# Four graph layers in one kernel: both last-layer pieces moved behind block 1 of a stripe, and ScalarE's sum of block 0 ahead of block 2

## The chip, the cores and the metric

The kernel runs on one core of one Trainium2 chip. The metric is the device time of one execution in microseconds (us), here the median of several runs. The profile is that of one execution.

## What is computed

Eight graphs of 2048 nodes with 64 features each, `adj` with 2048 x 2048 fp32 entries per graph, go through four layers, each followed by a residual and a layer norm. Cut to what matters here:

```python
# layer 0: symmetric, gated, degree-normalised adjacency
Ws = 0.5 * (W + jnp.swapaxes(W, -1, -2));  A = jax.nn.sigmoid(U @ U.T)
K = Ws * A[None]
d = jax.lax.rsqrt(jnp.maximum(K.sum(axis=-1), EPS))
y0 = w_scale * jnp.einsum('bnm,bmc->bnc', K * d[:, :, None] * d[:, None, :], x)
# layer 1: three times relu(adj @ (h @ W + b)), then h @ Wout + bout
# layer 2: einsum('bmn,bmo->bno', adj, x @ weight) + bias
# layer 3, the last:
y = jnp.matmul(adj, x) + x
y = jnp.matmul(y, weight) + bias        # then row norm, batch norm, mask, relu
```

## The kernel before

One core runs five engines, each with its own instruction list written out by hand; semaphores tie them together. The graphs come one after another.

**Stripes, blocks, units.** Layer 0 goes through a graph in 16 stripes (`i`) of 128 columns of `adj`, each in four blocks (`q`) of 512 entries. For a block TensorE runs a *unit* (`unit`, lines 450 and 453): four fp32 transposes of a column block from `col_ring` into one of two PSUM buffers `turn`, then one bf16 matmul for the gate into `uu`. Blocks 0 and 2 use buffer 0, blocks 1 and 3 buffer 1 (`q % 2`), so a unit waits for `at_lo` of the block two before it, and for its column block from DMA (`col_in`).

**What the other engines do with a block.** ScalarE (`head`, lines 814 and 817) copies `turn` to fp16 (`at`, the high part) and makes the sigmoid `gate`. VectorE (`unit`, lines 1039, 1040, 1045) adds the row block to `turn` (this is `K` before the gate, in `k_slot`, which is part of the tile `pair`), then takes the low part `turn - at`, which frees the buffer (`at_lo`), and for blocks 1 and 3 multiplies by the gate and sums up. For blocks 0 and 2 GpSimd multiplies (`k_even`, line 1472) and ScalarE sums the result (`k_sum`, line 823). When a stripe's sums are there, VectorE makes the degree, GpSimd `d` and `v` (line 1485), and TensorE adds the stripe's *K product* to `acc` (`k_pair`, line 461, two fp32 matmuls of 64 output rows each, which show as four records).

**The merged stage.** In graphs 1 to 7 the last layer of the graph before is worked off in the same loop (`layers_3_and_0`). Its product `adj @ x` reads the fp16 copy `at` of the old graph, stripe by stripe, just before layer 0 of the new graph overwrites it. One stripe of it has two *pieces* (`at_product` with q = 0 and 1, line 563), six fp16 matmuls each into the two banks of `acc` that the K product does not use. The pieces of stripe i + 2 stand in stripe i, so stripes 14 and 15 have none. The product of `x` itself (`add_x`, line 601) stands behind stripes 1 and 2. Graph 0 has the same loop without pieces (`two_stripes`).

**What sets the order.** Every engine runs its list in order; nothing is reordered. TensorE's order in a stripe of before is unit 0, K product, unit 1, piece, unit 2, piece, unit 3, K product. ScalarE's is in `pair_of_stripes`: blocks 1 and 2, the sum of block 0, block 3, block 0 of the next stripe, the sum of block 2. In the last two stripes it also evacuates the finished last-layer product (`evacuate`, line 879). SyncE issues the loads of the next stripe: a column block when the old one has been turned (line 348), a row half behind blocks 0 and 2 (line 354).

Of the kernel before, what the change touches and what calls it, by code (L numbers as in the profile page):

```python
# [33 lines left out]
T = N // P  # L34
TP = T // 2
# [7 lines left out]
KP = Q // 2  # L43
# [7 lines left out]
def build(nc, x_in, adj, mask_in, ut, wscale, w0, w1, w2, wout, l2w, l3w, b0, b1, b2, bout, l2b, l3b,  # L51
          gamma, beta, ident_in, fold_in, pick_in, out):
    ctx = ExitStack()
    with ctx:
# [387 lines left out]
        def _(pe):  # L442
# [115 lines left out]
            def x_pair(i, q, home, first=False, last=False):  # L558

                for n, (part_, h) in enumerate(((0, 0), (0, 1), (1, 0))):  # L560
                    for g in range(2):
                        c = (q + g * KP) * W
                        mm = nc.tensor.matmul(acc[g * C:(g + 1) * C, home, :], xs[:, i, part_ * C:(part_ + 1) * C],  # L563
                                              at[:, h, i, c:c + W], start=(first and n == 0), stop=(last and n == 2))
                return mm
# [21 lines left out]
            def at_product(i, q):  # L587

                mm = x_pair(i, q, KP + q, first=(i == 0), last=(i == T - 1))
                if q == KP - 1:  # L590
                    mm.then_inc(at_used, 1)
                elif i == T - 1:
                    mm.then_inc(prod, 1)
# [32 lines left out]
            def layers_3_and_0(b):  # L626

                unit(b, 0, 0)
                unit(b, 0, 1)
                pe.wait_ge(e_sum, b * 2 * EPI)  # L630
                fill(acc[:, 0, :], 16)
                pe.wait_ge(x_lo, b * 4 - 1 + OPEN)
                for i in range(2):
                    for q in range(KP):
                        at_product(i, q)
                for i in range(T):
                    n, s = b * T + i, i % 2
                    for q in range(Q):
                        if i > 0 or q > 1:
                            unit(b, i, q)  # L640
                        if q == 0 and i > 1:
                            k_pair(n - 2, s, 1, first=(i == 2))
                        elif q in (1, 2) and i + 2 < T:
                            at_product(i + 2, q - 1)
                        elif q == Q - 1 and i > 0:
                            k_pair(n - 1, 1 - s, 0, first=(i == 1))
                    if i == 1:
                        pe.wait_ge(x_lo, b * 4 + OPEN)
                    if i in (1, 2):
                        add_x(i - 1)  # L650
# [156 lines left out]
        def _(act):  # L807
            def head(b, i, q):

                n = b * T + i  # L810
                act.wait_ge(turned[q], n + 1 + OPEN)
                if q == 0:
                    act.wait_ge(at_used, n + 1)
                nc.scalar.activation(at_q(0, i, q), turn[:, q % 2, :], ACT.Copy).then_inc(at_hi[q], 1)  # L814
                act.wait_ge(uu_done[q], n + 1)
                act.wait_ge(k_done[(q + 2) % Q], n + int(q >= 2) + OPEN)
                nc.scalar.activation(gate[:, q % 2, :], uu[:, q % 2, :], ACT.Sigmoid).then_inc(gated[q], 1)  # L817

            def k_sum(n, s, q):

                act.wait_ge(k_done[q], n + 1 + OPEN)
                k = k_slot[:, s, q * W:(q + 1) * W]
                nc.scalar.activation(k, k, ACT.Copy, accum_out=part[:, s, q:q + 1]).then_inc(k_summed, 1)  # L823

            def pair_of_stripes(b, jj, last, with_y=False):

                for s in range(2):
                    i = jj * 2 + s
                    head(b, i, 1)
                    head(b, i, 2)  # L830
                    if with_y:
                        evacuate(b - 1, 3, s)
                    k_sum(b * T + i, s, 0)
                    head(b, i, 3)
                    if not (last and s == 1):
                        head(b, i + 1, 0)
                    k_sum(b * T + i, s, 2)

            def squares(b, e, h):
                act.wait_ge(e_sum, b * 2 * EPI + 2 * e + h + 1)  # L840
# [69 lines left out]

            def layers_0_to_2(b, with_stats=False):
                if with_stats:
                    head(b, 0, 0)
                    with act.Fori(0, TP - 1) as jj:
                        pair_of_stripes(b, jj, False)
                else:
                    with act.Fori(2, TP - 1) as jj:
                        pair_of_stripes(b, jj, False)
                pair_of_stripes(b, TP - 1, True, with_y=with_stats)
                nc.scalar.activation(warm[:, :], ones[:, 0:1], ACT.Sqrt)  # L920
                for c in range(KP):
                    evacuate(b, 0, c)
# [60 lines left out]
                nc.scalar.activation(rounded[lr], k_slot[:, lr, :], ACT.Copy).then_inc(u_rounded, 1)  # L983
            act.wait_ge(consts_in, N_CONSTS * 16)
            nc.scalar.activation(ident16[:, :], ident[:, :], ACT.Copy).then_inc(const_made, 1)
            head(0, 0, 0)
            pair_of_stripes(0, 0, True)
            act.wait_ge(u_step, W0_STEP)
            for h in range(2):
                act.dma_start(w0s[(h + 1) * C - 1:(h + 1) * C, :], b0.rearrange("(a h) -> a h", a=1)).then_inc(b0_in, 16)  # L990
            head(0, 2, 0)
            pair_of_stripes(0, 1, False)
            layers_0_to_2(0)
            with act.Fori(1, B) as b:
                layers_0_to_2(b, True)
# [607 lines left out]
```

## Time and profile before

| | |
|---|---|
| device time, median of 3 runs | 2369.55 us (2366.19 to 2370.52) |
| the profiled execution | 2378.62 us, span 2376.8 us |
| TensorE busy | 93% of the span |
| VectorE, ScalarE, GpSimd busy | 53%, 42%, 25% |
| merged stage's regular stripes | about 328 to 403 us for graph 1, and so in graphs 2 to 7 |

A row of the order of time has the start, the duration, the engine, the line and operation, what is written from what, and how many instructions it merges; square brackets hold the idle time of the engine before it and what ended that. PE is TensorE's matmul side, PEld its weight loads, DVE is VectorE, ACT ScalarE, POOL GpSimd, SPq SyncE's queue. Ends of matmuls are modelled: the start of the next one is the better mark.

### The profile page before, as it was taken

The page shows a single profiled execution, that of the slowest core. Times are in us where ns is not written, and L with a number is a line of the kernel's source. Part 1 is how long each engine was busy: PE and PEld are TensorE (multiplying, and loading weights), DVE is VectorE, ACT ScalarE, POOL GpSimd, SP SyncE. Part 2 cuts the span into 40 slices and gives each one's busy share as a digit, 9 for nine tenths or more (in the row PEclk, how much of TensorE's full clock was granted, in tenths as well). Part 3 has the DMA queues.
Part 4 walks back from the last instruction along what each step waited for, and adds up shares of the span by engine and source line. Part 5 has one row for each costly group of instructions (what it writes and reads, how often), then busy time and mean ns, then how long its engine had stood idle before and what let it go on. Part 6 is the DMA issues. An engine that isn't in the chain of part 4 may idle for free.

```text
span 2376.8 us, 42103 instructions
## 1 busy us (share of the span) xinstructions
PE 2213.4 (93%) x13154; PEld 1040.1 (44%) x13154; DVE 1268.7 (53%) x2653; ACT 988.4 (42%) x2097; POOL 593.5 (25%) x588
## 2 busy tenths in 40 slices
PE   4889999999999989999999999999999998999986
PEld 2344444453445434454444534444344543445354
DVE  7951189422982159721795129932498115962147
ACT  5831068212761047510673117711376104841036
POOL 2510034200532024400342004420154002530014
PEclk9999999999999999999999999999999999999998
DMA  8920689018970289414991178801895038931531
GB/s 237 321 102 18 242 261 294 36 45 296 301 236 27 106 291 304 149 45 170 293 305 65 45 272 280 280 27 67 294 303 187 31 136 284 310 116 45 211 144 72
DMA packets 337731, 430.43 MB, mean 181 GB/s; under 512 B 17234, under 2 KB 280404, under 8 KB 323156
## 3 DMA queue, kind: packets, MB, share of 16 engines
q1 hardware_dynamic: 335056, 419.79, 52.8%
q10 hardware_dynamic: 2564, 8.92, 1.1%
q8 instruction: 99, 1.62, 0.3%
q14 instruction: 12, 0.10, 0.0%
HBM read 416.58 MB, written 12.06 MB: 180 GB/s over the span
## 4 chain that ended last, share of the span: by engine, by line
PE 77%; DVE 8%; DMA 5%; issue 5%; ACT 3%; POOL 1%; SPq 0%; ACTq 0%; POOLq 0%; DVEq 0%
PE acc L563 14%; PE side L450 10%; PE acc L518 9%; PE acc L519 9%; PE acc L520 9%; PE acc L461 8%; PE acc L581 6%; DMA col_ring<-adj 3%; PE side L453 3%; PE side L508 2%; DVE at L1040 2%; ACT gate L817 1%; PE acc L607 1%; PE side L468 1%; DVE pair L1039 1%
## 5 line engine op out<-in xcount | busy, mean ns | idle before, releaser
L1472 POOL TENSOR_TENSOR pair<-pair,gate 128x512 f32<-128x512 f32 x256 | 326.3, 1275 | 604.4 <-DVE pair L1039 576.6
L450 PE MATMUL side<-ident,col_ring 128*128 128x128 f32 x2048 | 336.1, 287 | 91.5 <-DVE at L1040 50.3
L563 PE MATMUL acc<-at,xs 128*64 128x512 f16 x3072 | 385.8, 392 | 18.7 <-DVE xs L1144 14.8
L518 PE MATMUL acc<-at,pair 128*128 128x512 f16 (+1 forms) x1024 | 388.4, 379 | 0.0
L519 PE MATMUL acc<-at,pair 128*128 128x512 f16 (+1 forms) x1024 | 388.1, 379 | 0.0
L520 PE MATMUL acc<-at,pair 128*128 128x512 f16 (+1 forms) x1024 | 388.1, 379 | 0.0
L450 PEld LDWEIGHTS side<-ident,col_ring 128*128 128x128 f32 x2048 | 216.7, 142 | 376.7 <-issue 239.6
L814 ACT ACTIVATE at<-side 128x512 f32 (+1 forms) x512 | 306.0, 598 | 179.0 <-PE side L450 159.8
L1040 DVE TENSOR_TENSOR at<-side,at 128x512 f32 (+1 forms) x512 | 349.8, 683 | 0.0
L817 ACT ACTIVATE gate<-side 128x512 f32<-128x512 f32 x512 | 305.1, 596 | 0.1
L461 PE MATMUL acc<-pair,v 128*64 128x512 f32 x1024 | 274.1, 619 | 7.3 <-POOL v L1485 7.3
L887 ACT ACTIVATE ht<-acc 128x512 f32<-128x512 f32 x64 | 38.2, 597 | 559.3 <-PE acc L520 559.3
L563 PEld LDWEIGHTS acc<-at,xs 128*64 128x64 f16 x3072 | 161.1, 112 | 210.9 <-issue 84.1
L1230 DVE TENSOR_TENSOR rows<-side,bias 128x512 f32<-128x512 f32 x64 | 44.1, 689 | 371.7 <-PE side L508 371.7
L1509 POOL TENSOR_TENSOR xs<-x,cbias 128x1024 f32<-128x1024 f32 x8 | 18.9, 2364 | 763.1 <-DVE x L1132 763.1
L1091 DVE TENSOR_TENSOR rows<-side,mask 128x512 f32<-128x512 f32 x16 | 11.1, 692 | 350.0 <-PE side L468 350.0
L453 PE MATMUL side<-ur,ul 128*128 128x512 bf16 x512 | 195.6, 382 | 0.0
L1039 DVE TENSOR_TENSOR pair<-row_ring,side 128x512 f32<-128x512 f32 x256 | 175.4, 685 | 30.3 <-ACT at L814 23.6
L1039 DVE TENSOR_TENSOR pair<-ht,side 128x512 f32<-128x512 f32 x256 | 175.4, 685 | 19.6 <-ACT at L814 14.6
L1045 DVE SCALAR_TENSOR_TENSOR pair<-pair,gate 128x512 f32<-128x512 f32 x256 | 174.9, 683 | 0.0
L823 ACT ACTIVATE pair<-pair 128x512 f32<-128x512 f32 x256 | 161.9, 633 | 2.8 <-POOL pair L1472 2.3
L518 PEld LDWEIGHTS acc<-at,pair 128*128 128x128 f16 (+1 forms) x1024 | 100.6, 98 | 134.7 <-issue 22.3
(182 smaller groups left out, 2189.8 us busy)
## 6 DMA issues: line engine op xcount, KB each, us to landing
col_ring<-adj SPq DMA_DIRECT2D x512, 256.0 KB, 4.8
row_ring<-adj SPq DMA_DIRECT2D x128, 512.0 KB, 5.4
ht<-adj SPq DMA_DIRECT2D x128, 512.0 KB, 5.5
pair<-adj SPq DMA_DIRECT2D x40, 1024.0 KB, 6.4
row_ring<-adj SPq DMA_DIRECT2D x32, 1024.0 KB, 5.4
col_ring<-adj SPq DMA_DIRECT2D x24, 1024.0 KB, 6.7
ht<-adj SPq DMA_DIRECT2D x16, 1024.0 KB, 6.5
xs<-adj SPq DMA_DIRECT2D x16, 512.0 KB, 4.6
```

What stands on the lines that cost most here:

```text
L450: mm = nc.tensor.transpose(turn[:, q % 2, t * P:(t + 1) * P], col_ring[:, q, t, :], ident[:, :])
L453: nc.tensor.matmul(uu[:, q % 2, :], ul[:, bass.ds(i * P, P)], ur[:, q * W:(q + 1) * W], start=True, stop=True).then_inc(uu_done[q], 1)
L461: mm = nc.tensor.matmul(acc[g * C:(g + 1) * C, q, :], v[:, s, :], k_slot[:, s, c:c + W], start=first, stop=last)
L518: nc.tensor.matmul(out_c, hi, at_q(0, j, c), start=start, stop=False)
L519: nc.tensor.matmul(out_c, hi, at_q(1, j, c), start=False, stop=False)
L520: return nc.tensor.matmul(out_c, lo, at_q(0, j, c), start=False, stop=stop)
L563: mm = nc.tensor.matmul(acc[g * C:(g + 1) * C, home, :], xs[:, i, part_ * C:(part_ + 1) * C], at[:, h, i, c:c + W], start=(first and n == ...
L814: nc.scalar.activation(at_q(0, i, q), turn[:, q % 2, :], ACT.Copy).then_inc(at_hi[q], 1)
L817: nc.scalar.activation(gate[:, q % 2, :], uu[:, q % 2, :], ACT.Sigmoid).then_inc(gated[q], 1)
L1039: nc.vector.tensor_tensor(k, row_slot(s)[:, q * W:(q + 1) * W], turn[:, q % 2, :], ALU.add).then_inc(row_used[q], 1)
L1040: nc.vector.tensor_tensor(at_q(1, i, q), turn[:, q % 2, :], at_q(0, i, q), ALU.subtract)\
L1472: nc.gpsimd.tensor_tensor(k, k, gate[:, 0, :], ALU.mult).then_inc(k_done[q], 1)
```

## The change

Two lists are written in another order; no operation is added or taken away. Line numbers of the changed kernel are 1 to 3 higher from line 671 on.

```diff
@@ TensorE, layers_3_and_0, in stripe i behind unit q
                         if q == 0 and i > 1:
                             k_pair(n - 2, s, 1, first=(i == 2))
-                        elif q in (1, 2) and i + 2 < T:
-                            at_product(i + 2, q - 1)
+                        elif q == 1 and i + 2 < T:
+                            for k in range(KP):
+                                at_product(i + 2, k)
                         elif q == Q - 1 and i > 0:
                             k_pair(n - 1, 1 - s, 0, first=(i == 1))
@@ ScalarE
-            def pair_of_stripes(b, jj, last, with_y=False):
+            def pair_of_stripes(b, jj, start=False, last=False, with_y=False):
                 for s in range(2):
                     i = jj * 2 + s
+                    head(b, i, 0)
+                    if not (start and s == 0):
+                        k_sum(b * T + i - 1, 1 - s, 2)
                     head(b, i, 1)
-                    head(b, i, 2)
                     if with_y:
                         evacuate(b - 1, 3, s)
                     k_sum(b * T + i, s, 0)
+                    head(b, i, 2)
                     head(b, i, 3)
-                    if not (last and s == 1):
-                        head(b, i + 1, 0)
-                    k_sum(b * T + i, s, 2)
+                if last:
+                    k_sum(b * T + i, 1, 2)
```

The callers follow: ScalarE's first pair of a graph stands ahead of the loop, which now runs from pair 1, and the calls of `head(b, 0, 0)` ahead of it fall away.

On TensorE, in the merged stage, one stripe of before (unit 1 waits for `at_lo3`, unit 2 for `at_lo0`, unit 3 for `at_lo1`, the next unit 0 for `at_lo2`):

```order
593 L450 MATMUL side<-ident,col_ring 128x128 [waits at_lo3,col_in1]
594 L450 MATMUL side<-ident,col_ring 128x128 x3
595 L453 MATMUL side<-ur,ul 128x512 [waits gated3]
596 L563 MATMUL acc<-at,xs 64x512 x6
597 L450 MATMUL side<-ident,col_ring 128x128 [waits at_lo0,col_in2]
598 L450 MATMUL side<-ident,col_ring 128x128 x3
599 L453 MATMUL side<-ur,ul 128x512 [waits gated0]
600 L563 MATMUL acc<-at,xs 64x512 x6
601 L450 MATMUL side<-ident,col_ring 128x128 [waits at_lo1,col_in3]
602 L450 MATMUL side<-ident,col_ring 128x128 x3
603 L453 MATMUL side<-ur,ul 128x512 [waits gated1]
604 L461 MATMUL acc<-pair,v 64x512 [waits v_done]
```

And the same place of the changed kernel, on to the next unit 0:

```order
589 L450 MATMUL side<-ident,col_ring 128x128 [waits at_lo3,col_in1]
590 L450 MATMUL side<-ident,col_ring 128x128 x3
591 L453 MATMUL side<-ur,ul 128x512 [waits gated3]
592 L563 MATMUL acc<-at,xs 64x512 x12
593 L450 MATMUL side<-ident,col_ring 128x128 [waits at_lo0,col_in2]
595 L453 MATMUL side<-ur,ul 128x512 [waits gated0]
596 L450 MATMUL side<-ident,col_ring 128x128 [waits at_lo1,col_in3]
598 L453 MATMUL side<-ur,ul 128x512 [waits gated1]
599 L461 MATMUL acc<-pair,v 64x512 [waits v_done]
601 L450 MATMUL side<-ident,col_ring 128x128 [waits at_lo2,col_in0]
```

The second piece moved from behind unit 2 to behind the first piece: between unit 1 and unit 2 stand 12 matmuls, between unit 2 and unit 3 none.

On ScalarE, one stripe in layer 0 of before, from block 1 on (L814 copies a block, L817 makes its gate, L823 sums):

```order
97 L814 ACTIVATE at<-side 128x512 [waits turned1]
98 L817 ACTIVATE gate<-side 128x512 [waits k_done3,uu_done1]
99 L814 ACTIVATE at<-side 128x512 [waits turned2]
100 L817 ACTIVATE gate<-side 128x512 [waits k_done0,uu_done2]
101 L823 ACTIVATE pair,part<-pair 128x512 [waits k_done0]
102 L814 ACTIVATE at<-side 128x512 [waits turned3]
```

And of the changed kernel:

```order
96 L815 ACTIVATE at<-side 128x512 [waits turned1]
97 L818 ACTIVATE gate<-side 128x512 [waits k_done3,uu_done1]
98 L824 ACTIVATE pair,part<-pair 128x512 [waits k_done0]
99 L815 ACTIVATE at<-side 128x512 [waits turned2]
100 L818 ACTIVATE gate<-side 128x512 [waits k_done0,uu_done2]
101 L815 ACTIVATE at<-side 128x512 [waits turned3]
```

The sum that waits for GpSimd's block 0 (`k_done0`) moved from behind block 2 to ahead of it. The sum of block 2 stays behind block 0 of the next stripe.

## Rows read from the trace of the kernel before

**Rows 1.** The page: busy time of each engine.
```profile
PE 2213.4 (93%) x13154; PEld 1040.1 (44%) x13154; DVE 1268.7 (53%) x2653; ACT 988.4 (42%) x2097; POOL 593.5 (25%) x588
```

**Rows 2.** Stretches (PE, PEld, DVE, ACT, POOL, granted clock, DMA share, GB/s): merged stage, graph 0's loop.
```profile
331.00:402.00 71.00, 71.00 (x425) 30.00 (x426) 67.23 (x149) 57.34 (x128) 35.36 (x43) 1.00 0.97 308
...
56.00:122.00 66.00, 54.12 (x285) 23.67 (x284) 63.78 (x142) 56.12 (x123) 34.03 (x42) 1.00 1.02 321
```

**Rows 3.** Order of time, TensorE and one row of VectorE, merged stage of graph 1.
```profile
328.52 0.66 PE L450 MATMUL side<-ident,col_ring 128*128 128x128 f32 x4
...
358.19 0.84 PE L563 MATMUL acc<-at,xs 128*64 128x512 f16 x6
358.96 0.66 PE L450 MATMUL side<-ident,col_ring 128*128 128x128 f32 x4
...
360.53 0.66 PE L450 MATMUL side<-ident,col_ring 128*128 128x128 f32 x4
...
360.67 0.68 DVE L1039 TENSOR_TENSOR pair<-ht,side 128x512 f32<-128x512 f32 x1
...
361.33 1.08 PE L461 MATMUL acc<-pair,v 128*64 128x512 f32 x4
...
362.34 0.66 PE L450 MATMUL side<-ident,col_ring 128*128 128x128 f32 x4
...
402.93 0.66 PE L450 MATMUL side<-ident,col_ring 128*128 128x128 f32 x4
```

**Rows 4.** Order of time, all engines, loop of graph 0 (units 1, 2 and 3).
```profile
80.73 0.42 PEld L450 LDWEIGHTS side<-ident,col_ring 128*128 128x128 f32 x4 [0.81 <-issue]
...
87.24 0.42 PEld L450 LDWEIGHTS side<-ident,col_ring 128*128 128x128 f32 x4 [0.81 <-issue]
...
87.63 0.68 DVE L1040 TENSOR_TENSOR at<-side,at 128x512 f32 x1
...
87.79 1.27 POOL L1472 TENSOR_TENSOR pair<-pair,gate 128x512 f32<-128x512 f32 x1 [1.73 <-DVE pair L1039]
88.03 0.60 ACT L814 ACTIVATE at<-side 128x512 f32 x1
...
88.37 0.42 PEld L450 LDWEIGHTS side<-ident,col_ring 128*128 128x128 f32 x4 [0.64 <-DVE at L1040]
...
88.71 0.69 DVE L1039 TENSOR_TENSOR pair<-ht,side 128x512 f32<-128x512 f32 x1
...
89.32 0.68 DVE L1040 TENSOR_TENSOR at<-side,at 128x512 f32 x1
...
90.12 0.42 PEld L450 LDWEIGHTS side<-ident,col_ring 128*128 128x128 f32 x4 [1.27 <-DMA col_ring<-adj]
...
90.53 0.68 DVE L1039 TENSOR_TENSOR pair<-ht,side 128x512 f32<-128x512 f32 x1
```

**Rows 5.** Order of time, the start of graph 1's merged stage.
```profile
306.68 3.43 PE L563 MATMUL acc<-at,xs 128*64 128x512 f16 x30
...
310.43 0.63 PE L450 MATMUL side<-ident,col_ring 128*128 128x128 f32 x4 [0.32 <-DVE at L1040]
```

**Rows 6.** The page: ScalarE's sums, count, busy time and mean ns of one.
```profile
L823 ACT ACTIVATE pair<-pair 128x512 f32<-128x512 f32 x256 | 161.9, 633 | 2.8 <-POOL pair L1472 2.3
```

**Rows 7.** Order of time, stripe 14 of graph 1: ScalarE's blocks 1 to 3, unit 3.
```profile
406.00 0.59 ACT L817 ACTIVATE gate<-side 128x512 f32<-128x512 f32 x1
...
407.01 0.59 ACT L817 ACTIVATE gate<-side 128x512 f32<-128x512 f32 x1
...
407.64 0.66 PE L450 MATMUL side<-ident,col_ring 128*128 128x128 f32 x4 [0.95 <-DMA col_ring<-adj]
...
408.01 0.68 DVE L1039 TENSOR_TENSOR pair<-row_ring,side 128x512 f32<-128x512 f32 x1
...
408.57 0.61 ACT L814 ACTIVATE at<-side 128x512 f16<-128x512 f32 x1
```

**Rows 8.** The tile col_ring from 340 to 400 us: issue to landing.
```profile
DMA to landing us min/median/max: 3.5/4.7/5.9
```

More of the change, by code:

```diff
@@ L912, in layers_0_to_2 @@
                 if with_stats:
-                    head(b, 0, 0)
-                    with act.Fori(0, TP - 1) as jj:
-                        pair_of_stripes(b, jj, False)
+                    pair_of_stripes(b, 0, start=True)
+                    with act.Fori(1, TP - 1) as jj:
+                        pair_of_stripes(b, jj)
                 else:
                     with act.Fori(2, TP - 1) as jj:
-                        pair_of_stripes(b, jj, False)
-                pair_of_stripes(b, TP - 1, True, with_y=with_stats)
+                        pair_of_stripes(b, jj)
+                pair_of_stripes(b, TP - 1, last=True, with_y=with_stats)
                 nc.scalar.activation(warm[:, :], ones[:, 0:1], ACT.Sqrt)
@@ L985, in _ @@
             nc.scalar.activation(ident16[:, :], ident[:, :], ACT.Copy).then_inc(const_made, 1)
-            head(0, 0, 0)
-            pair_of_stripes(0, 0, True)
+            pair_of_stripes(0, 0, start=True)
             act.wait_ge(u_step, W0_STEP)
@@ L990, in _ @@
                 act.dma_start(w0s[(h + 1) * C - 1:(h + 1) * C, :], b0.rearrange("(a h) -> a h", a=1)).then_inc(b0_in, 16)
-            head(0, 2, 0)
-            pair_of_stripes(0, 1, False)
+            pair_of_stripes(0, 1)
             layers_0_to_2(0)
```

## The prediction

> **What bounds the kernel now.** I read the page first, then the busy time by stretches, then the merged stage in order of time. The page says that TensorE is busy for 93% of the span, while VectorE is busy for 53% [rows 1]. An average hides the stage that is changed, so the second view takes two stretches apart [rows 2]. In the merged stage (331 to 402 us) TensorE is busy for all 71.00 us, VectorE for 67.23 and ScalarE for 57.34, and the DMA engines have a share of 0.97. In the same loop of graph 0, which has no last-layer pieces, TensorE is busy for only 54.12 of 66 us and VectorE for 63.78.
>
> The order of time shows why [rows 3]. One stripe is four units (transposes and the gate matmul of a block), two K products and two last-layer pieces. A unit takes 0.80 us from its start to the next start (360.53 to 361.33), a K product 1.01 (361.33 to 362.34), a piece 0.77 (358.19 to 358.96). 4 x 0.80 + 2 x 1.01 + 2 x 0.77 = 6.76, and the stripes do follow each other every 6.77: from 328.52 (unit 0 of stripe 3) to 402.93 (unit 0 of stripe 14) are 11 stripes in 74.41 us. So in the middle of this stage TensorE's own row of work is the bound, and no wait counts.
>
> What the row of work covers matters for the change. A `turn` buffer serves blocks 0 and 2, the other one blocks 1 and 3, and a unit may start only when VectorE has read the block two before it. That path is measured where TensorE does wait for it, in graph 0 [rows 4]: unit 1 starts at 87.24, ScalarE's copy at 88.03 (+0.79), VectorE's sum at 88.71 (+0.68), its second reading at 89.32 (+0.61), and unit 3 starts at 90.12 (+0.80). Together **2.88 us** from a unit to the unit that takes over its buffer. The other side of the cycle, unit 3 to K product, unit 0, K product, unit 1, is 0.80 + 1.01 + 0.80 + 1.01 = 3.62, and 2.88 + 3.62 = 6.50 is exactly that loop's period (80.73 to 87.24). Graph 0 is thus bound by a cycle of waits through one buffer, not by an engine's sum of work.
>
> **The change, edit 1: both pieces behind unit 1.** In the merged loop of before unit 2 to unit 0 of the next stripe is unit, piece, unit, K product: 0.80 + 0.77 + 0.80 + 1.01 = 3.38, longer than the 2.88 that the buffer needs. With the piece taken away it is 0.80 + 0.80 + 1.01 = **2.61**, which is shorter. So the next unit 0 now waits for VectorE. From unit 0 to unit 2 it becomes 0.80 + 1.01 + 0.80 and two pieces in a row. Two in a row are cheaper than 2 x 0.77: 30 such matmuls take 3.43 us [rows 5] and 6 take 0.84 [rows 3], so one more costs (3.43 - 0.84) / 24 = 0.108, and 12 take 0.84 + 6 x 0.108 = 1.49. The next unit starts 0.07 before the modelled end, as behind 6 (0.77 against 0.84), which leaves 1.42. TensorE's own work falls to 6.76 - 0.12 = 6.64 per stripe. The cycle is 0.80 + 1.01 + 0.80 + 1.42 = 4.03, and then from unit 2 to the next unit 0 the same four steps as in graph 0, 2.88. **4.03 + 2.88 = 6.91** against 6.77: +0.14 per stripe.
>
> VectorE does not rescue it. Before, it reads block 2 only at 360.67, 1.71 behind unit 2, since it is busy with block 1 until then [rows 3]. Now the copy of block 2 comes 0.77 later, VectorE runs out of work for some 0.4 us after block 1's product, and the whole of that is late for unit 0. The buffer of blocks 1 and 3 has room: 0.80 + 1.42 + 0.80 = 3.02 against 2.88. The K product behind unit 3, which waits for GpSimd's `v`, stands as far behind unit 0 as before, less the 0.12 saved.
>
> Neither end of the path is sure. After a short wait in graph 0 the unit started 0.74 behind VectorE's start (87.63 to 88.37) instead of 0.80 [rows 4], which would make the cycle 6.85, +0.08. If two pieces saved nothing it would be 7.02, +0.25. I take 6.91: unit 3's wait shows 0.80 (89.32 to 90.12), and on ScalarE unit 2's copy has nothing in front of it. It holds for the 11 stripes per graph from 3 on; stripes 14 and 15 have no piece, and stripes 1 and 2 have the added x product and a long VectorE reduction, where TensorE waits anyway. 7 graphs x 11 x 0.14 = **10.8 us** (6 to 19).
>
> At the start of the stage 6 more piece matmuls stand ahead of unit 2: 6 x 0.108 = 0.65, of which 0.32 was idle (the 30 end at 310.11, the unit starts at 310.43) [rows 5]. That is at most 0.33 per graph, and the two buffers' waits behind it shift by about 0.2: **1.4 us**, 0 to 2.3.
>
> **Edit 2: ScalarE sums block 0 ahead of block 2.** No instruction is added. Block 2's copy now queues behind a sum that waits for GpSimd's product of block 0. In graph 0 it is tight [rows 4]: GpSimd's 1.27 from 87.79 ends at 89.06, the sum takes 0.63 [rows 6], so block 2's copy starts at 89.70, VectorE could read 0.68 later, at 90.38, and it comes to that block only at 90.53. Cover 0.15, cost 0; what goes over it is paid by 13 stripes of one graph. In the merged loop unit 1 to unit 2 is 0.80 + 1.42 = 2.22 instead of graph 0's 1.13 (87.24 to 88.37), so the sum has 1.1 us more room. Had it stayed behind block 2, it would stand in front of block 3's copy, now 0.80 behind block 2's.
>
> In the last pair of each graph from 1 on, an evacuation moves ahead of block 2 as well [rows 7]. Block 2's gate, evacuation and sum took 1.56 until block 3's copy (407.01 to 408.57); with block 1's gate at 406.00 block 2's copy comes at 407.56, and VectorE reads 0.68 later, at 408.24 instead of 408.01. That is 0.23 late, and in stripe 15 some 0.15 by the same steps. TensorE waits for the end of VectorE's chain there. 7 x 0.4 = **2.8 us**, 0 to 4.
>
> **DMA.** The column block of unit 3 is requested when unit 3 has been turned, right behind block 2's column and a row half on SyncE's queue. Those two used to be asked for 1.57 us earlier, now 0.80. Landing takes 4.7 us in the median and up to 5.9 [rows 8], and 1 MB of columns and 1 MB of rows per stripe is 304 GB/s at 6.91, where graph 0 moved 321 [rows 2]. The mean has room, single blocks don't: one unit of stripe 14 waited 0.95 for its column already [rows 7]. A late unit 3 is free for the first 0.27 us (2.88 - 2.61), which unit 0 would wait anyway. I put 0.04 per stripe on it, **3 us**, 0 to 12.
>
> **Clock.** In graph 0's loop TensorE had a granted clock of 1.00 with 12 of 66 us idle [rows 2], so 0.3 us of idleness per stripe leaves it there.
>
> **Sum.** 10.8 + 1.4 + 2.8 + 3 = +18 us, on the profiled execution's 2378.62 as on the median of 2369.55 (both run the same waits; the profiled one lies 9 us above the median): **2387.6 us**.
>
> **Rivals.** (1) *TensorE stays the bound and the batch pays.* Then each of the 77 stripes costs 6.64 instead of 6.77, -10 us, 2359.5. It decides at a path of 2.61 us from unit 2 to unit 0; the rows show 2.82 to 2.88, and nothing in the change shortens a step. For it speaks that VectorE is idle for 3.8 of 71 us, so its sum of work alone would allow 6.4. The Trainium skill, in Perfetto Trace Analysis, section Matmul Optimizations, says that matmuls should execute back to back in batches; by that alone this rival would win. Its section Optimizing Tensor Performance has independent matmul groups overlap the evacuation of the ones before, which is the cover that this edit moves away from unit 2, and [rows 3] shows that cover in place. Chance 0.07. (2) *Saving and wait cancel*: a path of 2.74 gives 6.77 and a time within 5 us of now. 0.08. (3) *DMA sets the pace*: columns of block 3 late by more than their 0.27 in most stripes, another 0.15 to 0.2 per stripe, 77 x 0.17 = 13 more, 2400. For it speaks the share of 0.97, against it that a longer stripe lowers the demand. 0.14. A sum of block 0 that comes 0.3 later than in these rows would cost graph 0 0.15 in 13 stripes, 2 us, and is inside the range. That the change doesn't do what it says is out: the orders show both moves. The forecast itself has 0.71.
>
> **Range and chances.** The low end is the 6.85 cycle alone, +6; the high end is +31, from a cycle near 7.02 with ends and some DMA: **2375 to 2401**. A measurement can tell about 0.2%, 5 us. Slower 0.85, within 0.2% 0.08, faster 0.07.
>
> **What would show it.** In the merged stage of after: unit 0 spaced 6.91 from stripe to stripe; TensorE idle about 0.27 in front of each unit 0 and put down to VectorE's line 1041, some 77 times more than before; unit 2 to unit 0 at 2.88; two pieces in 1.42; VectorE idle once per stripe, waiting for ScalarE's copy of block 2; graph 0 still at 6.50. I am wrong if unit 0 follows unit 2 after 2.61, if graph 0's period grows, or if most of the idleness is put down to columns.

## The result, and the profile after the change

The changed kernel takes 2383.89 us (median of 4 runs, 2382.73 to 2385.8), the kernel before 2369.48 us beside it. The ratio is 1.0054, 95% interval 1.0042 to 1.0066: **14.4 us slower** by the medians (10.0 to 15.6 by the interval). The forecast was 2387.6 us. Ratios here are of executions in the chip's fast state: one of the twelve of a later kernel (ScalarE's new list alone) took 2870.5 us at a mean granted clock of 0.75 and is not in its ratio.

The two profiled executions lie only 5.4 us apart (spans 2382.2 and 2376.8 us), since the one of before had two slow starts: in graphs 1 and 7 its stripe 0 took 17.6 and 17.7 us, in the five others 12.7 to 12.9. (After, it took 15.3 in graph 7 and 13.0 to 13.4 in the others.) Below, the traces are therefore compared stage by stage and not by their spans.

The page after, busy time by engine, against [rows 1]:

```profile
PE 2177.4 (91%) x13063; PEld 1045.7 (44%) x13154; DVE 1269.9 (53%) x2653; ACT 994.4 (42%) x2097; POOL 590.6 (25%) x588
```

VectorE, ScalarE and GpSimd do the same work as before to within 6 us. TensorE's lower figure is in part its 91 fewer recorded matmuls (13063 for 13154), so its busy time is not compared; where units start is. The same two stretches as in [rows 2]:

```profile
331.00:402.00 71.00, 65.89 (x400) 29.66 (x404) 65.30 (x143) 56.31 (x122) 34.44 (x41) 1.00 0.96 300
56.00:122.00 66.00, 53.26 (x279) 23.48 (x282) 63.88 (x143) 56.00 (x123) 33.90 (x41) 1.00 1.04 323
```

In the merged stage TensorE was busy for all 71.00 us; now it is idle for 5.1 of them, at a granted clock of 1.00 as before. Nine waits of 0.37 and one of 0.19 in front of unit 0, and one of 0.99 for a column block, make 4.5 of that. VectorE is busy for 65.30 of the 71.00 us, so its sum of work is not the bound either. Who TensorE waits for stands in the view of waits after (engine, line, what it waited for: us in total, times, longest):

```profile
PE side L450 <- DVE at L1041: 78.5, 167, 1.4
...
ACT pair L824 <- POOL pair L1473: 24.6, 31, 1.9
...
PE side L450 <- DMA col_ring<-adj: 20.3, 24, 1.6
```

Before, the first row read 50.3 us in 91 times (line 1040 then) and the third 16.2 in 15. So TensorE waits for VectorE 76 times more: 66 of the waits stand in the 77 stripes 3 to 13, where before had none. The second row is ScalarE's sum waiting for GpSimd's product (2.3 us before, [rows 6]): three times in graph 0 and four times in each later graph, three of them at the start of the merged stage. In order of time, one stripe of graph 1's merged stage after the change, against [rows 3]:

```profile
356.54 1.31 PE L450 MATMUL side<-ident,col_ring 128*128 128x128 f32 x8
...
357.32 0.60 ACT L815 ACTIVATE at<-side 128x512 f32 x1 [0.42 <-PE side L450]
...
358.00 0.69 DVE L1040 TENSOR_TENSOR pair<-ht,side 128x512 f32<-128x512 f32 x1 [0.32 <-issue]
...
358.61 0.68 DVE L1041 TENSOR_TENSOR at<-side,at 128x512 f32 x1
...
359.44 0.63 PE L450 MATMUL side<-ident,col_ring 128*128 128x128 f32 x4 [0.37 <-DVE at L1041]
...
361.22 0.66 PE L450 MATMUL side<-ident,col_ring 128*128 128x128 f32 x4
...
362.03 1.49 PE L563 MATMUL acc<-at,xs 128*64 128x512 f16 x12
```

The first row is units 2 and 3 in a row (8 transposes). Block 2 is copied at 357.32, which VectorE has been waiting for since its product of block 1 (0.32 idle), it reads the buffer at 358.00 and 358.61, and unit 0 of the next stripe starts at 359.44, 2.90 behind unit 2, after an idle 0.37. Unit 1 follows 1.78 later, the two pieces at 362.03, and the next unit 2 at 363.44, 1.41 behind the pieces' start (4.00 behind unit 0). The cycle is 2.90 + 4.00 = 6.90. Over all 77 stripes the median spacing is 6.905 us, where it was 6.764.

The time splits as follows. Each figure is a distance between starts of transposes (in the first row, from the start of the first piece), summed over the seven graphs from 1 on; the last column is the difference, taken before rounding. "Late" is what single stripes take above the median.

| part | before | after | difference |
|---|---|---|---|
| stripe 0 from the stage's first piece on, 7 x median | 47.3 | 49.8 | +2.6 |
| stripes 3 to 13, 77 x median | 520.8 | 531.7 | +10.9 |
| the same, late | 2.0 | 3.4 | +1.4 |
| stripe 1 | 49.5 | 47.1 | -2.4 |
| stripe 2 | 56.1 | 56.5 | +0.4 |
| stripes 14 and 15, to unit 3 of 15 | 77.9 | 79.6 | +1.7 |
| graph 0, all stripes | 104.9 | 105.8 | +0.9 |
| sum | | | +15.4 |

The sum lies inside the interval of the measured difference, near its upper end. What comes ahead of the first piece is left out, as the slow starts lie there. The stretches from the end of one merged stage to the next graph are not in the table either: in all 1162.1 us before and 1158.5 after. Nine other kernels below have 1156.7 to 1162.0 there, so single executions tell no more.

### The profile page after: what moved, and what is told of

It reads as the page before. It is cut to its first block, busy times and chain, and to the rows that moved or that the text cites. A ratio compares the mean times of both kernels' runs of the same rounds, so it can differ in the third digit from the quotient of the medians.

```text
span 2382.2 us, 41820 instructions
## 1 busy us (share of the span) xinstructions
PE 2177.4 (91%) x13063; PEld 1045.7 (44%) x13154; DVE 1269.9 (53%) x2653; ACT 994.4 (42%) x2097; POOL 590.6 (25%) x588
## 4 chain that ended last, share of the span: by engine, by line
PE 67%; DVE 9%; issue 7%; DMA 7%; ACT 6%; POOL 2%; SPq 1%; ACTq 1%; POOLq 0%; DVEq 0%
PE acc L563 11%; PE acc L518 9%; PE acc L519 9%; PE acc L520 9%; PE side L450 7%; PE acc L581 6%; PE acc L461 6%; DMA col_ring<-adj 5%; ACT at L815 3%; PE side L508 2%; DVE at L1041 2%; ACT gate L818 2%; PE side L453 1%; PE side L468 1%; DMA ht<-adj 1%
## 5 line engine op out<-in xcount | busy, mean ns | idle before, releaser
L563 PE MATMUL acc<-at,xs 128*64 128x512 f16 x3072 | 361.1, 385 | 19.4 <-DVE xs L1145 16.2
L461 PE MATMUL acc<-pair,v 128*64 128x512 f32 x1024 | 273.0, 617 | 12.7 <-POOL v L1486 6.6
L1040 DVE TENSOR_TENSOR pair<-ht,side 128x512 f32<-128x512 f32 x256 | 175.0, 683 | 25.8 <-issue 15.4
L453 PE MATMUL side<-ur,ul 128*128 128x512 bf16 x421 | 161.8, 384 | 0.0
```

Of the source, the lines that this page charges most:

```text
L453: nc.tensor.matmul(uu[:, q % 2, :], ul[:, bass.ds(i * P, P)], ur[:, q * W:(q + 1) * W], start=True, stop=True).then_inc(uu_done[q], 1)
L461: mm = nc.tensor.matmul(acc[g * C:(g + 1) * C, q, :], v[:, s, :], k_slot[:, s, c:c + W], start=first, stop=last)
L1040: nc.vector.tensor_tensor(k, row_slot(s)[:, q * W:(q + 1) * W], turn[:, q % 2, :], ALU.add).then_inc(row_used[q], 1)
```

## Experiments

All times are compared with the kernel before in the same series of runs, whose median was 2371.4 to 2372.6 us. The theory is the prediction's: a cycle of waits through the buffer of blocks 0 and 2. Cut lines of code and rows are marked by three dots.

### One edit at a time

The first kernel is the kernel before with the TensorE half of the change alone: both pieces behind unit 1, ScalarE's list as it was.

> Edit 1 alone: both pieces behind unit 1, ScalarE's list as before. Theory A (unit 0 waits for the buffer of block 2: 4.03 + 2.88 per stripe): regular stripes of the merged stage at 6.90, graph 0 unchanged at its start, last stripes not later; 77 x 0.135 + 2 for single late columns = +12, about 2382 (2379 to 2385). Theory B (the sum ahead of block 2 is what costs): no loss here, 2370, or 2360 if the batch pays. Theory C (edit 2 is what keeps edit 1 cheap, since the sum would stand in front of block 3's copy): over 2386.

Measured: 2392.6 us, ratio 1.0089 (1.0074 to 1.0104), **+20.5 us**.

The second is the kernel before with the other half alone, ScalarE's new list.

> Edit 2 alone: ScalarE's new list, pieces behind units 1 and 2 as before. Theory A: merged stripes at 6.77, the loss is graph 0's first three stripes (+0.9) and the last pair of seven graphs (7 x 0.25): about 2372 (2370 to 2374). Theory B: most of the 14 us, 2382 to 2384. Theory C: as A.

Measured: 2373.19 us, ratio 1.0005 (0.9996 to 1.0014), **+1.1 us**.

The time with the sums alone is as the theory had it. With the pieces alone it is above the theory's 2379 to 2385 us, and it is what theory C had named (over 2386). The merged stripe is 6.907 us in the first kernel and 6.764 us in the second: the whole of the 0.141 comes from the pieces, and C's cost is not there. But the two do not add up: 20.5 + 1.1 is more than 14.4. Of these 7.2 us 6.1 sit where the prediction had looked least, at the start of the stage (sums of seven graphs against before, stripe 0 as in the table above):

| | pieces alone | sums alone | both |
|---|---|---|---|
| stripe 0 | +1.2 | +2.6 | +2.6 |
| stripe 1 | +1.3 | -1.9 | -2.4 |
| stripe 2 | +3.0 | +0.5 | +0.4 |
| sum | +5.5 | +1.2 | +0.6 |

In stripe 0 the new list costs. Graph 3 with the sums alone, in order of time:

```profile
865.50 0.63 PE L450 MATMUL side<-ident,col_ring 128*128 128x128 f32 x4 [0.32 <-DVE at L1040]
...
866.14 0.63 ACT L823 ACTIVATE pair<-pair 128x512 f32<-128x512 f32 x1 [0.79 <-POOL pair L1472]
...
866.77 0.58 ACT L814 ACTIVATE at<-side 128x512 f16<-128x512 f32 x1
...
868.87 0.63 PE L450 MATMUL side<-ident,col_ring 128*128 128x128 f32 x4 [0.95 <-DVE at L1040]
```

The first row is unit 2. ScalarE waits 0.79 for GpSimd's product of block 0 and sums it, so block 2's copy comes 1.27 behind its unit (0.76 before, at the same place), and unit 0 of the next stripe waits 0.95 for VectorE (0.59 before).

In stripes 1 and 2 the old list costs, once the pieces stand in a row: in stripe 1 unit 3 then comes 1.11 behind unit 2 (1.54 before), and the sum of block 0 stands in front of block 3's copy. That is theory C's step. Stripe 1 of graph 3 with the pieces alone (unit 3, sum, copy), then with both edits (unit 3, copy):

```profile
878.49 0.63 PE L450 MATMUL side<-ident,col_ring 128*128 128x128 f32 x4 [0.24 <-DVE at L1041]
...
879.13 0.63 ACT L824 ACTIVATE pair<-pair 128x512 f32<-128x512 f32 x1
...
879.74 0.60 ACT L815 ACTIVATE at<-side 128x512 f32 x1
```

```profile
877.05 0.63 PE L450 MATMUL side<-ident,col_ring 128*128 128x128 f32 x4 [0.24 <-DVE at L1041]
...
877.77 0.60 ACT L815 ACTIVATE at<-side 128x512 f16<-128x512 f32 x1
```

The copy is 1.25 behind its unit in the first and 0.72 in the second. VectorE's long reduction follows 3.75 and 3.45 behind unit 3, and unit 2 of the next stripe waits for VectorE for 0.56 and 0.24. This is read from the traces; no run took that sum away by itself.

GpSimd's little `v` looks like a link too, and is none for the start of the stage. With the pieces alone (first row) it mostly takes 0.80 us, with both edits (second row) 0.29:

```profile
352.46 0.80 POOL L1486 TENSOR_TENSOR v<-y,d 128x64 f32 x1 [0.19 <-POOL d L1482]
```

```profile
356.83 0.29 POOL L1486 TENSOR_TENSOR v<-y,d 128x64 f32 x1 [0.18 <-POOL d L1482]
```

In the first it started 0.03 behind a product of VectorE (352.43). The K product's weight load then waits for `v` in 90 places instead of 23. But 54 of the 67 more stand in stripes 4 to 13, which still take 6.907 us, the rest in stripes 14 and 15, and stripes 1 and 2 have none more.

### The pieces elsewhere

Both pieces in a row, but behind unit 2 instead of unit 1, in the kernel before (so with ScalarE's old list):

```diff
-                        elif q in (1, 2) and i + 2 < T:
-                            at_product(i + 2, q - 1)
+                        elif q == 2 and i + 2 < T:
+                            for k in range(KP):
+                                at_product(i + 2, k)
```

> Both pieces behind unit 2, ScalarE's list as before. Theory A is symmetrical: now unit 0 to unit 2 is 0.80 + 1.01 + 0.80 = 2.61, under the 2.88 of the buffer, and the other half 0.80 + 1.42 + 0.80 + 1.01 = 4.03; the stripes come every 6.91 again and TensorE idles in front of unit 2 instead of unit 0: about 2381 (2378 to 2385). Rival D (the loss comes from block 2 reaching VectorE late and leaving it without work): block 2 comes early here, so TensorE's own 6.64 or the old 6.77 per stripe, 2360 to 2370.

Measured: 2398.28 us, ratio 1.0111 (1.0096 to 1.0126), **+26.2 us**. The merged stripe is 6.922, so the cycle turned over as expected: now unit 2 to unit 0 takes 4.00 and unit 0 to unit 2 takes 2.92, with TensorE waiting in front of unit 2. Unit 2, the pieces, and the next unit 2:

```profile
336.62 0.63 PE L450 MATMUL side<-ident,col_ring 128*128 128x128 f32 x4 [0.24 <-DVE at L1041]
...
337.39 1.49 PE L563 MATMUL acc<-at,xs 128*64 128x512 f16 x12
...
343.55 0.63 PE L450 MATMUL side<-ident,col_ring 128*128 128x128 f32 x4 [0.24 <-DVE at L1041]
```

The time is above the theory's 2378 to 2385 us all the same: 16 us are at the start of the stage (stripe 1 +12.0, stripe 2 +4.2). In front of unit 2 TensorE waits 0.97 in stripe 1 and 1.48 in stripe 2 (medians; 0.20 and 0.76 before, where a piece stood there), and the pieces behind it come on top.

Next the full change, with the last 2 of the 12 piece matmuls put back behind unit 2 (`steps` says which of a piece's three pairs of matmuls run; the helper's lines for it are left out here):

```diff
-                            for k in range(KP):
-                                at_product(i + 2, k)
+                            at_product(i + 2, 0)
+                            at_product(i + 2, 1, steps=(0, 1))
+                        elif q == 2 and i + 2 < T:
+                            at_product(i + 2, 1, steps=(2,))
```

> The changed kernel with the last two of the twelve piece matmuls put back behind unit 2 (10 + 2). Theory A: unit 2 to unit 0 is 2.61 + 0.22 + 0.10 for one more change of operands = 2.93, over 2.88, so the wait is gone and the stripes come every 6.76 by TensorE's work; what is left of the loss is edit 2's 2 to 3 us: about 2372 (2370 to 2375). A rival by which the loss grows with the matmuls that are moved: two thirds of it stay, about 2380.

Measured: 2375.4 us, ratio 1.0015 (1.0006 to 1.0024), **+3.3 us**. That is at the upper edge of the theory's 2370 to 2375 and far from the rival's 2380. Two matmuls as cover are enough: unit 2 to unit 0 is 2.95, just above the 2.90 of the buffer, and the stripe is back at 6.764. Its late stripes sum to 5.2 us (2.0 before); 12 of the 14 that are over 0.1 us late have a wait for a column block.

### Shorter paths for the buffer: a test that tested something else

To shorten the path by one of VectorE's two readings, the low part goes first and K is made from the fp16 copy of the block:

```diff
-                nc.vector.tensor_tensor(k, row_slot(s)[:, q * W:(q + 1) * W], turn[:, q % 2, :], ALU.add).then_inc(row_used[q], 1)
                 nc.vector.tensor_tensor(at_q(1, i, q), turn[:, q % 2, :], at_q(0, i, q), ALU.subtract)\
                   .then_inc(at_lo[q], 1)
+                nc.vector.tensor_tensor(k, row_slot(s)[:, q * W:(q + 1) * W], at_q(0, i, q), ALU.add).then_inc(row_used[q], 1)
```

> The changed kernel, with VectorE's two readings of the turned block in the other order: the low part is taken first, and K is then made from the fp16 copy of the block and so needs the buffer no more (this changes the arithmetic: K is made from the rounded block and not from the fp32 one, so the output is a little off the reference). The buffer is free after ScalarE's copy and one reading of VectorE instead of two; the instructions and their sizes stay. Theory of the prediction (the path from the end of unit 2 over copy and both readings back to unit 0 sets the 6.91 us of a merged stripe, since nothing stands beside unit 2 any more): that path falls by one reading, 0.68 us, from 2.90 to about 2.2 us, so TensorE's own work is the longest again: the merged stripes fall to 6.55 to 6.75 us, TensorE's idle time put to VectorE before a unit falls from 78.5 us to under 30 us, the time to 2360 to 2372 us. Rival (the two pieces in a row or the column blocks' transfers cost the time, whatever VectorE does): the stripes stay at 6.85 to 6.92 us and the time at 2380 to 2386 us.

Measured: 2559.89 us, ratio 1.0804 (1.0778 to 1.083).

> The kernel before with the same edit: low part first, K from the fp16 copy (the output is a little off the reference). Theory of the prediction (before the change a piece of 1.1 us stands beside the first reading, TensorE's own work of 6.76 us bounds the stripe and the path over VectorE has cover): the merged stripes stay at 6.74 to 6.78 us, and only starts and ends of stages gain: 2364 to 2370 us. Rival (VectorE's path is bound in both kernels, and the change only adds to it): the stripes fall below 6.70 us here too, and the time to below 2362 us.

Measured: 2516.18 us, ratio 1.0605 (1.059 to 1.0621).

> The changed kernel with the early release, and in graph 0 ScalarE's old list (copies of the second and third block in a row, then the sum), the new one from graph 1 on; as before the output is a little off the reference. In graph 0 no last-layer pieces stand between the units, so a sum ahead of the third block's copy has little cover. Theory of the prediction: merged stripes as with the early release alone, and graph 0 at 6.40 to 6.50 us per stripe in place of a longer one: 2 to 14 us below the changed kernel with the early release alone, 2352 to 2368 us. Rival (the sum's place in graph 0 is covered, as the prediction had it for the changed kernel): the same time as the changed kernel with the early release alone, within 1.5 us.

Measured: 2547.58 us, ratio 1.0749 (1.0727 to 1.077).

Every expected time failed, the theory's and the rival's, by over 140 us; only the distance of the mixed one, 12 us below the first, is inside what was expected (2 to 14). The trace of the first of them says why; these are rows of GpSimd and VectorE in order of time:

```profile
358.08 1.27 POOL L1473 TENSOR_TENSOR pair<-pair,gate 128x512 f32<-128x512 f32 x1 [1.41 <-DVE pair L1042]
...
358.52 1.37 DVE L1042 TENSOR_TENSOR pair<-row_ring,at 128x512 f32<-128x512 f32 x1
...
361.15 0.68 DVE L1042 TENSOR_TENSOR pair<-ht,at 128x512 f32<-128x512 f32 x1
...
361.91 1.27 POOL L1473 TENSOR_TENSOR pair<-pair,gate 128x512 f32<-128x512 f32 x1 [2.56 <-DVE pair L1042]
...
362.79 0.93 DVE L1042 TENSOR_TENSOR pair<-ht,at 128x512 f32<-128x512 f32 x1
```

K's sum (line 1042) takes 0.68 when GpSimd stands still, and 0.93 or 1.37 when it starts while GpSimd's product (line 1473) runs. In both cases it ends 0.54 behind the product's end (358.08 + 1.27 = 359.35 against 359.89; 363.18 against 363.72), and 0.54 to 0.55 behind in all 251 cases of that trace, so nearly all of its 0.68 ran after GpSimd was done. Before the edit this sum had one operand in PSUM and took 0.67 to 0.69, also in the 255 cases in which it started beside the same product; with both in SBUF it is shut out. The Trainium skill, SBUF — State Buffer, section SBUF: two separate sides, describes such a lock, held for a whole instruction, between GpSimd and a VectorE operation with two SBUF inputs; the trace agrees, and the 0.80 of `v` above fits the same lock taken the other way round.

The busy time by stretches of the kernel before with this edit shows what it did (VectorE is the third engine):

```profile
331.00:402.00 71.00, 60.96 (x385) 26.05 (x383) 68.13 (x129) 49.52 (x108) 33.82 (x36) 1.00 0.85 266
```

VectorE is busy for 96% of it and TensorE for 86%: the stripe of 7.66 us is nearly VectorE's own work, held up by GpSimd. These three runs thus say nothing on the cycle, for or against. Of the 12 us between the first and the mixed one 9 are in graph 0 (its stripes take 131.2 us in the one, 122.2 in the other). That can't be put down to ScalarE's list alone, because TensorE's clock differed too. The stretch of graph 0's loop in the first, then in the mixed one:

```profile
56.00:122.00 66.00, 50.33 (x220) 20.90 (x221) 58.83 (x112) 42.42 (x94) 28.00 (x33) 0.84 0.79 251
```

```profile
56.00:122.00 66.00, 46.95 (x242) 20.05 (x242) 64.30 (x121) 48.31 (x105) 31.79 (x34) 1.00 0.86 271
```

The granted clock is 0.84 in the first, a mixture of its levels of 2.4 and 1.2 GHz, and 1.00 in the mixed one. Which came first, the slower stripes or the lower clock, stays open. The edit changed two things, where only one was in the expectation.

### The path again, by size

This time no operand moves. From graph 1 on VectorE's second reading takes fewer columns (`w`), and what the other columns should get is left out:

```diff
+                w = W if type(b) is int else 384
-                nc.vector.tensor_tensor(at_q(1, i, q), turn[:, q % 2, :], at_q(0, i, q), ALU.subtract)\
+                nc.vector.tensor_tensor(at_q(1, i, q)[:, 0:w], turn[:, q % 2, 0:w], at_q(0, i, q)[:, 0:w], ALU.subtract)\
                   .then_inc(at_lo[q], 1)
```

> The changed kernel; from graph 1 on VectorE's second reading of the turned block (the low part) takes 384 of the 512 columns, the other 128 keep graph 0's values, which is left out of the computation. No operand moves: both readings keep one operand in PSUM, so the 0.92 us and 1.37 us of the early release don't come in. The reading falls by about 0.17 us (0.68 times a quarter). Theory of the prediction (unit 2 to unit 0 is a path over the copy and VectorE's two readings, 2.90 us, and bounds the stripe): the path falls by 0.17 us to 2.73 us, the merged stripe from 6.905 to 6.73 us or so, 77 stripes give 13 us, the time 2367 to 2373 us. Rival (TensorE's row of pieces or the column transfers bound it): stripes within 0.03 us of 6.905 us, the time 2380 to 2385 us.

Measured: 2372.1 us, ratio 1.0002 (0.9991 to 1.0012).

> The same with 256 of 512 columns. Theory of the prediction: the reading is 0.34 us shorter, the path 2.56 us, the cycle with the path would be 6.57 us, so TensorE's own work takes over where it is longer: the merged stripe stops between 6.55 us (a unit behind a unit starts after 0.71 us, as the trace after shows) and 6.64 us (the prediction's figure with 0.80 us). 77 stripes give 20 to 27 us against the changed kernel, less what late column blocks give back: 2357 to 2366 us. Rival: stripes at 6.90 us, 2380 to 2385 us.

Measured: 2361.4 us, ratio 0.995 (0.9935 to 0.9964).

> The kernel before, with the low part on 256 of 512 columns from graph 1 on, the rest left out. Theory of the prediction: before the change the stripe is bound by TensorE's own work and the path has cover, so the merged stripe stays at 6.74 to 6.77 us, and only starts and ends of the stages gain: 2362 to 2370 us. Rival (VectorE's readings bind in both kernels): stripes fall by 0.1 us or more, under 6.66 us, and the time to 2361 us or less.

Measured: 2357.62 us, ratio 0.9939 (0.9924 to 0.9954).

The reading took 0.682 at full size, and in the two changed ones (duration in ns, least, median, most):

```profile
L1042 DVE TENSOR_TENSOR at<-side,at x512: 547/550/684, 26.9 to 2091.0; 128x384 f32 x131, 128x512 f32 x19, 128x384 f16<-128x384 f32 x18, 128x512 f16<-128x512 f32 x3
```

```profile
L1042 DVE TENSOR_TENSOR at<-side,at x512: 414/417/684, 26.9 to 2081.6; 128x256 f32 x131, 128x512 f32 x19, 128x256 f16<-128x256 f32 x18, 128x512 f16<-128x512 f32 x3
```

It got 0.132 and 0.265 shorter. These are the medians of the 77 merged stripes:

| kernel | reading | unit 2 to unit 0 | unit 0 to unit 2 | stripe |
|---|---|---|---|---|
| after | 0.682 | 2.904 | 4.001 | 6.905 |
| after, 384 columns | 0.550 | 2.771 | 4.002 | 6.774 |
| after, 256 columns | 0.417 | 2.637 | 4.003 | 6.64 to 6.67 |
| before | 0.68 | 3.383 | 3.381 | 6.764 |
| before, 256 columns | 0.417 | 3.383 | 3.381 | 6.765 |

In the changed kernel each nanosecond off VectorE's reading comes off the stripe; in the kernel before none does. That is the difference between a path that bounds and one that has cover, and it settles the cause of the longer merged stripe. (Where TensorE's own work would stop the fall is not reached: at 256 columns the step of 2.637 is still 2.904 less 0.265, to within 0.002.)

The kernel before with 256 columns came out faster than expected, 15 us below the kernel before, and so under the rival's 2361; but its stripes stand still. Its gain is outside the regular stripes, for instance in stripe 0 of each graph (11.92 to 12.53 us, against 12.7 to 12.9 in the undisturbed starts of before) and in stripe 2 (-3.6 us in all). Not all of the 15 was placed.

With 256 columns the changed kernel stays 4 us behind that one, although its usual stripe is 0.1 to 0.12 us shorter. 21 of its 77 stripes are over 0.1 us late; against 6.64 us each, the 77 are 14.9 us late in all, where after had 3.4 against its 6.905. TensorE waits more often for column blocks, in the view of waits:

```profile
PE side L450 <- DMA col_ring<-adj: 37.5, 45, 1.6
```

After had 20.3 us in 24 times.

### Fewer column bytes

To see whether this lateness is the transfers' bandwidth, each column block loads three of its four tiles from stripe 2 on. The load of the fourth is left out, so TensorE works on older values there; its instructions stay the same:

```diff
-                sp.dma_start(col_ring[:, q, :, :],
-                             adj[bass.ds(b, 1), q * W:(q + 1) * W, bass.ds(i * P, P)]
+                sp.dma_start(col_ring[:, q, 0:tq, :],
+                             adj[bass.ds(b, 1), q * W:q * W + tq * P, bass.ds(i * P, P)]
...
-                        blocks(b, jj * 2 + s, s)
+                        blocks(b, jj * 2 + s, s, tq=3)
```

> The changed kernel with the low part on 256 of 512 columns from graph 1 on, and from stripe 2 of each graph on each column block loads 3 of its 4 tiles (192 KB instead of 256 KB; the fourth keeps old values, so its products are left out of the computation in effect). With the low part alone 21 of 77 merged stripes were over 0.1 us late for a column block, 13 us in all. If that is the transfers' bandwidth (DMA share 0.98, 2 MB per stripe in 6.64 us): the lateness goes, all 77 stripes stand at 6.64 to 6.67 us, their sum falls from 526 to 513 to 516 us, the time from 2361 to 2342 to 2352 us. If it is when the pieces in a row free the column blocks: the sum stays over 522 us and the time at 2356 to 2362 us.

Measured: 2347.7 us, ratio 0.9895 (0.9879 to 0.9911). This kernel also has the reading of 256 columns. Its 77 stripes take 514.3 us instead of 526.2, and are 3.1 us late in all instead of 14.9. So that lateness is the transfers'.

> The changed kernel with the shorter column blocks alone (3 of 4 tiles from stripe 2 on). Theory of the prediction (VectorE's path sets 6.91 us, the transfers add only some late stripes, 3.4 us in all): the usual merged stripe stays at 6.90 to 6.91 us with no late ones, 532 us for 77, and the time falls by 3 to 10 us (starts and ends of stages too), to 2374 to 2381 us. Rival of the prediction (the transfers set the pace): with a quarter of the column bytes gone the stripe falls below 6.80 us and the time below 2372 us.

Measured: 2377.96 us, ratio 1.0025 (1.0015 to 1.0035), **+6.1 us**. Here not one of the 77 stripes is late, and each takes 6.906. Its stretch of the merged stage and its first two waits of unit starts:

```profile
331.00:402.00 71.00, 67.35 (x416) 30.47 (x414) 65.67 (x145) 56.99 (x124) 33.97 (x42) 1.00 0.86 264
```

```profile
PE side L450 <- DVE at L1041: 88.5, 185, 1.4
...
PE side L450 <- DMA col_ring<-adj: 7.2, 7, 2.5
```

The DMA share falls from 0.96 to 0.86, and the stripe does not move: the rival in which the transfers set the pace is out for the changed kernel. They are next in line, though. When the cycle is shortened to 6.64 with full column blocks, the stripes gain 77 x 0.265 = 20.4 us and late columns take 11.5 of them back. Graph 0's usual stripe stays at 6.50 here too, so the transfers do not set that one either.

## Why the prediction was right, and where it was not

- **The cycle of a merged stripe: right.** Predicted 4.03 + 2.88 = 6.91 and +0.14; measured 6.905 and +0.141, as 4.00 + 2.90 by the starts of transposes and as 4.03 + 2.88 by those of their weight loads, which is the mark of the graph 0 rows. 77 stripes give 10.9 us for the 10.8 forecast. The series by size shows the mechanism and not only the sum. Inside it one size was off: a unit right behind a unit starts after 0.71 us, not 0.80. The cycle does not show it, since the 0.09 saved goes into the wait: the idle time in front of unit 0 is 0.37 and not 0.27.
- **The row that gave the path: a reading to guard.** Unit 3's start in [rows 4], from which the last 0.80 was taken, has its wait put down to a column block and not to VectorE. It was VectorE all the same: that start is 0.12 behind the end of VectorE's reading (90.00), 0.12 is also the distance in the merged stage of after, and with a quarter fewer column bytes it stays 0.12.
- **The buffer of blocks 1 and 3: "has room, 3.02 against 2.88" was off, at no cost.** By weight loads unit 1 to unit 3 is 2.88 after the change, 0.12 behind VectorE's reading of block 1, so the room is gone. With 384 columns that reading is 0.13 shorter and unit 3's transposes still follow unit 2's by 0.71, so nothing was paid for it.
- **Late column blocks: over-sized.** Put at 3 us (0 to 12), measured 1.4.
- **The start of the stage: over-sized, and right in part by luck.** The step "6 more piece matmuls stand ahead of unit 2 ... at most 0.33 per graph" holds: from the stage's first piece to unit 2 of stripe 0 it is 3.75 before and 4.01 after. But what became of it behind unit 2 is not the 1.4 us (0 to 2.3) of a shift. Over stripes 0 to 2 the change costs 0.6 us: +2.6, -2.4 and +0.4. The prediction gave ScalarE's list no part in this stretch, and it has two: it makes stripe 0 longer by 0.37 per graph, and in stripes 1 and 2 it takes away what the pieces alone would cost there.
- **Graph 0: "cover 0.15, cost 0" was wrong, by 0.9 us.** The usual stripe still takes 6.50, as forecast. But the cover was read from the usual stripe only. Stripe 0 went from 7.48 us to 7.86; it is 7.86 with ScalarE's new list alone and 7.48 with the pieces alone, so these 0.38 are the list's. Stripe 2 went from 7.94 to 8.44, but is anything from 8.00 to 8.52 in the other kernels with the new list, and up to 8.56 with the old one. It is a small cost, and only its first part is shown.
- **The last pairs: over-sized.** 2.8 us forecast (0 to 4), 1.7 measured. With ScalarE's list alone they cost 1.1, with the pieces alone, which leave the evacuation where it was, 2.5. So ScalarE's list with its evacuation is worth about 1.1 when it is changed alone, and the prediction, which had put the whole term on the evacuation, had given the pieces no share.
- **Two smaller signs: right.** VectorE is idle once per stripe ahead of block 2 (0.32, put to "issue" by the profile, but it starts 0.08 behind the end of ScalarE's copy, 357.32 + 0.60), and two pieces take 1.41 for the 1.42 forecast.
- **Clock: right**, 1.00 in both stretches.

With +18 forecast and +14.4 measured (+15.4 placed), the excess over what was placed is the late columns (1.6), the last pairs (1.1) and the stage start (0.8), less graph 0's 0.9. All four are sizes of small terms, and it is luck that they partly cancel. The cycle, 10.8 of the 18, needed none.

Of the rivals, the first (TensorE stays bound and the batch pays) failed on its own condition: it needed unit 0 to follow unit 2 after 2.61 us, and it follows after 2.90. The batch does save time on TensorE, whose merged stripe would be shorter with both pieces in a row, as the 6.64 us at 256 columns shows; but there was a buffer behind it. The Trainium skill, in Perfetto Trace Analysis, section Matmul Optimizations, asks for matmuls back to back in batches, because the engine scales its power with its use. TensorE's granted clock was 1.00 in the merged stage in both orders, so nothing was to be won by that here; what the row saved was 1.41 for two pieces against 1.54. The rule of the Trainium skill that independent matmuls overlap an evacuation (same page, section Optimizing Tensor Performance) decided: taking that overlap away cost 0.14 us per stripe, and 2 of the 12 matmuls put back restored it.

No kernel among these that computes the whole is faster than the kernel before. The closest, with ScalarE's new list alone, can't be told from it. The second rival (saving and wait cancel) needed a path of 2.74, and the third (the transfers set the pace) is out by the run with fewer column bytes. A variant in which VectorE's first reading does not wait for ScalarE's copy was not tried.

## What to carry to other kernels

Before you batch work on the busiest engine, list what each gap between two uses of a buffer was covering, and compare each gap with the buffer's own path (copy, readings, restart). A total with room to spare does not help if one gap falls below it: 3.38 + 3.38 was free here, 2.61 + 4.00 was not, and 2.95 + 3.81 was free again. To prove which of two paths bounds, shorten one operation by its size in both kernels and see which stripe follows; change nothing else, and least of all the memory an operand comes from.

## What was not expected of the hardware

- A VectorE sum with both operands in SBUF (0.68 us alone) mostly took 0.93 or 1.38 us when it started with GpSimd's product under way, while the same sum with one operand in PSUM was never held (0.67 to 0.69 over 512 instances before). The other way round, GpSimd's `v` of 0.29 took 0.80 when it started behind VectorE's product of two SBUF tiles, and its `d` of 0.55 took 1.00 beside the edited sum.
- A unit with another unit right behind it takes 0.71 us until that one starts; with a K product or a piece behind it, 0.80.
- 256 of 512 columns take 0.417 us on VectorE against 0.682, so a halved operation keeps 0.61 of its time.
